# Splitting the experts' weights straight into SBUF, most of them during the expert stage, and summing v on VectorE

## The chip, the cores and the metric

The kernel runs on one core of one Trainium2 chip. Its metric is the device time of one execution in microseconds (us). Three runs of the kernel before took 1385.09, 1393.39 and 1381.79 us, a median of 1385.09. The profile comes from one more execution, which took 1387.81 us.

A core has five engines that run their own instruction streams and meet only at semaphores: TensorE (PE: matmuls, with its weight loads shown as PEld), VectorE (DVE), ScalarE (ACT), GpSimd (POOL) and SyncE (SP, which here only issues DMAs; its instructions show as SPq). An engine that waits on a semaphore holds up everything that stands behind the wait in its stream.

## The reference, cut to what matters

A transformer block: layer norm, then a linear attention and a mixture of experts on the same normalised rows, both added to x.

```python
xn = _layernorm(x)                                   # x: (8, 1024, 256)
x = x + attention(xn) + ffn(xn)

# attention: 16 heads of 16, features relu(normalised q or k @ projection) + 0.1, 64 per head
KV    = einsum('bhsf,bhsd->bhfd', Kp, V)
K_sum = sum(Kp, axis=s)
out   = einsum(Qp, KV) / einsum(Qp, K_sum)           # then @ Wo + bo

# ffn: 8 experts, top 2, capacity 2561 rows per expert
probs = softmax(xf @ router_w.T); k_probs, k_idx = top_k(probs, 2)
h = silu(einsum('ech,ehf->ecf', buf, w1))            # w1: (8, 256, 1024)
out_buf = einsum('ecf,efh->ech', h, w2)              # w2: (8, 1024, 256)
ffn = sum over the two experts of out_buf * k_probs, + xn
```

The kernel does its matmuls in float16 with each float32 operand split into a high half and the rest, in three passes (high by high, high by low, low by high). So every weight of an expert is needed as two float16 parts. "Splitting" is making these two parts: ScalarE writes the high part (a scaled copy, float32 to float16), VectorE the low part (scaled value minus the high part).

The constant 0.1 in the features is taken apart from the relu: besides relu(K)ᵀV the kernel needs the plain sum of v over all tokens of a batch row. v lies in SBUF as 8 tiles of 128 tokens by 256 columns. Adding the 8 tiles to one is "v summed over the tiles"; the result (`vsum`) goes through one matmul with a constant matrix.

## The kernel before, in words

**Attention stage.** It goes over the 8 batch rows (b) in turns. Each engine has its own turn function (`pe_turn`, `act_turn`, `dve_turn`, `pool_turn`, `sp_turn`), written out by hand, and the order of the calls in it is the order of its stream. A turn of b finishes batch row b (key-value sums, query features, division, output projection, router choice, scatter of token numbers into a slot table in DRAM) and prepares row b + 1 (projections, norms, key features). In a turn of b before the change:

- SP loads x of b + 2, stores the normalised rows of b + 1, and moves the weights of expert e = b: four chunks c = 0 to 3 (two of w1, two of w2, each 128 by 1024 float32, 512 KB). `w_load` (L373) brings a chunk into one of two raw buffers, `w_store` (L385) writes the split chunk (512 KB) to the DRAM table `experts_split`.
- ACT and DVE split the chunks: `w_high` (L500, its activation L505) and `w_low` (L1233, its instruction L1236), four times each per turn, two in the middle of the turn between work for the norms and two near its end.
- GpSimd computes the low half of the normalised rows (`x_low`), issues 16 indirect DMAs into the slot table (`scatter`, L1062), refines the inverse norms of the second half (`norm_refine`, L1050 to L1055), and sums v (`v_total`, three additions L1028, L1030, L1032 of 1024, 512 and 256 columns). The DVE's `v_over_norm` (L1271 to L1273) waits for the refined norms. ACT waits for `vsum_ready` before the first query features (`q_relu`, L532), since the scratch of the sum lies under their buffer.

**The seam.** All expert weights stand in the SBUF as `we` (8 times 16 KB per partition) under the buffers of the attention, except the place of expert 0, which is free from the start. SP reloads expert 0 from DRAM before the last turn. After the last turn it waits until all output rows are stored and the tile table is there, and then issues expert 1, the transposes of tile 0, expert 2, the transposes of tile 1 and so on (L491 and L439), each load after the one before has landed.

**Expert stage.** A table of 71 tiles (MT) of 256 rows says which expert each belongs to; tiles come expert by expert, at most 11 and on average about 9 for each. For tile t:

- GpSimd gathers the rows by indirect DMA (L1139), three tiles ahead (`gather(t + 3)` in round t), and adds the finished rows of tile t to the output in DRAM (L1146).
- SP issues two DMA transposes, `rows_turn(t)` (L439), into one of four buffers (XT = 4). They wait for the gather and for the tile four back.
- PE: `hidden(t)` (L953, 48 matmuls of 256 columns, into four PSUM banks), then `expert_out(t - 1)` (L969, 48 more). `hidden(t)` waits for the expert's weights and for the transposed rows.
- ACT: four silus (L642), then the scaling of the output of t - 1 (L652). DVE: `hidden_split(t)`, four pairs of L1488 and L1490, each after its silu.

The semaphore `w_lo` counts the chunks whose low part is written, over all experts (chunk c of expert e is number 4e + c). `w_load` waits on it until its raw buffer is free.

```python
def w_load(sp, e, c):
    ...
    if c >= 2:
        hold(sp, w_lo, e * 4 + c - 1)
    sp.dma_start(dst, src).then_inc(w_in[c % 2], 16)
...
def rows_turn(sp, t):
    sp.wait_ge(rows_in[t % XR], (t // XR + 1) * 32)
    if t >= XT:
        sp.wait_ge(mh_filled, (t - XT) * 4 + 4)
    for a in range(2):
        sp.dma_start_transpose(moe_xT[t % XT][...], xg[:, t % XR, a, :]).then_inc(rows_turned[t % XT], 16)
```

## Time and profile before

| what | value |
|---|---|
| median of 3 runs | 1385.09 us (1381.79 to 1393.39) |
| the profiled execution | 1387.81 us, its span 1386.2 us |
| PE / DVE / ACT / POOL busy | 87% / 61% / 45% / 52% of the span |
| TensorE clock granted, mean | 0.926 of full |
| attention stage, about | from the start to 607 us |
| first hidden matmul of the expert stage | 623.59 us |
| expert stage, about | 623.6 to 1386.2 us, 71 tiles |
| DMA traffic | 133.73 MB, mean 96 GB/s |

The profile page shows two stages with different limits in its 40 slices: in the first 18 slices DVE is the busiest engine and PE has holes; from slice 18 on PE is at 9 tenths throughout, and DVE and ACT are at 3 to 4 and 2 to 3 tenths. The shares over the whole span are means over both. In the rows below, "issue" as the cause of a wait means that the profile shows nothing that the engine waited for; for a PE that waits on a DMA's semaphore it can stand in place of the DMA. A granted clock of 1.00 is 2.4 GHz and 0.50 is 1.2 GHz.

### The profile page before, as it was taken

To read this page: it belongs to the slowest core of one execution; us is meant where nothing else is said; L and a number is where in the kernel's file an instruction comes from. 1 tells how busy PE (TensorE), PEld (TensorE's weight loads), DVE (VectorE), ACT (ScalarE), POOL (GpSimd) and SP (SyncE) were. 2 spreads that over 40 slices of the span, in tenths; PEclk is the share of its full clock that TensorE was granted. 3 is DMA by queue.
4 is the path that set the end of the run, shared out by engine and by line. 5 is a ranking of instruction groups with operands and counts; after the bars stand their busy time and mean duration, and the time that the engine had idled before them with its cause. 6 is when DMAs were issued, how large, how long until landed. Compare 5 with 4: busy or idle time off the path is not lost.

```text
span 1386.2 us, 38134 instructions
## 1 busy us (share of the span) xinstructions
PE 1202.6 (87%) x14334; PEld 976.1 (70%) x14334; DVE 839.0 (61%) x1942; ACT 627.9 (45%) x1108; POOL 715.1 (52%) x660
## 2 busy tenths in 40 slices
PE   4678787878787878439899999999999999999997
PEld 2545464646454546228788888888888888888886
DVE  6789988999998886834344344344344444434432
ACT  4567776777776767323232332333233233233222
POOL 3327272727272727442555555555555555555553
PEclk9889987999998978569999999999999999999998
DMA  4105050606050406079644444444444444444451
GB/s 148 47 33 184 32 184 32 185 32 184 33 184 32 154 32 215 2 226 284 187 78 78 74 72 79 76 69 79 76 73 77 76 77 75 73 74 76 78 73 16
DMA packets 156139, 133.73 MB, mean 96 GB/s; under 512 B 93825, under 2 KB 144258, under 8 KB 154946
## 3 DMA queue, kind: packets, MB, share of 16 engines
q1 hardware_dynamic: 122338, 95.58, 24.2%
q0 software_dynamic: 33632, 35.71, 16.3%
q8 instruction: 129, 2.11, 0.7%
q14 instruction: 40, 0.33, 0.1%
HBM read 61.83 MB, written 52.61 MB: 83 GB/s over the span
## 4 chain that ended last, share of the span: by engine, by line
PE 70%; DVE 18%; issue 5%; ACT 4%; DMA 1%; POOL 1%; SPq 0%; DVEq 0%; ACTq 0%; POOLq 0%
PE bank L953 27%; PE bank L969 26%; DVE area L1342 4%; PE bank L777 3%; PE bank L805 3%; PE bank L836 3%; DVE area L1244 2%; PE bank L822 2%; PE bank L862 2%; PE bank L741 1%; PE bank L716 1%; DVE area L1367 1%; DVE area L1374 1%; DVE area L1236 1%; DVE area L1333 1%
## 5 line engine op out<-in xcount | busy, mean ns | idle before, releaser
L953 PE MATMUL bank<-area 128*128 128x256 f16 x3408 | 388.6, 275 | 21.0 <-DMA area<-xg 17.1
L1488 DVE TENSOR_SCALAR area<-area 128x512 f16<-128x512 f32 x284 | 128.5, 452 | 425.1 <-ACT area L642 421.8
L969 PE MATMUL bank<-area 128*128 x3408 | 383.5, 273 | 0.0
L953 PEld LDWEIGHTS bank<-area 128*128 x3408 | 335.6, 99 | 62.8 <-issue 21.8
L969 PEld LDWEIGHTS bank<-area 128*128 128x128 f16 x3408 | 333.3, 98 | 38.7
L1146 POOL DMA_INDIRECT out_dram<-area,mt x142 | 228.8, 1611 | 236.2 <-ACT area L652 209.7
L1062 POOL DMA_INDIRECT slot_table<-area x128 | 147.4, 1151 | 215.3 <-DVE dump_f L1321 174.4
L642 ACT ACTIVATE area<-bank 128x512 f32<-128x512 f32 x284 | 169.5, 597 | 191.7 <-PE bank L953 191.2
L652 ACT ACTIVATE area<-bank,mt 128x256 f32<-128x256 f32 x142 | 59.5, 470 | 329.5 <-PE bank L969 329.5
L1490 DVE SCALAR_TENSOR_TENSOR area<-area 128x512 f16<-128x512 f32 x284 | 196.7, 693 | 9.8
L1139 POOL DMA_INDIRECT xg<-xn_split,mt x142 | 143.0, 1007 | 45.8 <-issue 42.7
L532 ACT ACTIVATE area<-bank 128x512 f16<-128x512 f32 x128 | 67.1, 603 | 73.9 <-PE bank L836 47.4
L1131 POOL DMA_DIRECT2D mt<-slot_table x71 | 54.0, 760 | 82.5 <-issue 82.5
L716 PE MATMUL bank<-area,w_hl 128*128 128x512 f16 x384 | 90.1, 394 | 1.3 <-ACT area L550 1.3
L1342 DVE SCALAR_TENSOR_TENSOR area<-bank,area 128x512 f16<-128x512 f32 x128 | 79.8, 683 | 11.6 <-ACT area L532 10.7
L836 PEld LDWEIGHTS bank<-area 128*128 128x128 f16 x1536 | 45.0, 106 | 55.6 <-issue 31.5
L836 PE MATMUL bank<-area 128*128 128x34 f16 x1536 | 47.2, 190 | 40.0 <-issue 17.5
L716 PEld LDWEIGHTS bank<-area,w_hl 128*128 128x128 f16 x384 | 37.8, 101 | 46.6 <-issue 7.9
L1023 POOL TENSOR_TENSOR area<-area 128x1024 f16<-128x1024 f32 x16 | 34.9, 2181 | 55.5 <-ACT area L544 55.5
L822 PE MATMUL bank<-area,p_hl 32*128 32x512 f16 x384 | 46.4, 467 | 17.8 <-DVE area L1342 16.0
L777 PE MATMUL bank<-p_hl,area 32*128 32x128 f16 x1536 | 52.3, 236 | 5.8 <-issue 5.8
L741 PEld LDWEIGHTS bank<-w_hl,area 128*128 128x128 f16 x384 | 35.5, 98 | 27.9 <-ACT area L579 7.9
(177 smaller groups left out, 1371.6 us busy)
## 6 DMA issues: line engine op xcount, KB each, us to landing
area<-in_w_dram SPq DMA_DIRECT2D x32, 512.0 KB, 6.0
experts_split<-area SPq DMA_DIRECT2D x32, 512.0 KB, 4.1
area<-experts_split SPq DMA_DIRECT2D x8, 2048.0 KB, 8.0
area<-in_x_dram SPq DMA_DIRECT2D x16, 512.0 KB, 7.1
xn_split<-area SPq DMA_DIRECT2D x16, 512.0 KB, 2.9
out_dram<-area SPq DMA_DIRECT2D x32, 256.0 KB, 5.1
xg<-xn_split,mt POOLq DMA_INDIRECT x142, 2.9
area<-xg SPq DMA_TRANSPOSE x142
```

What stands on the lines that cost most here:

```text
L642: nc.scalar.activation(h32[j].rearrange("p a b -> p (a b)"), big[j][:, :], ACT.Silu, scale=1.0 / R_SCALE).then_inc(mh_silu, 1)
L716: mm = nc.tensor.matmul(big[n][:, :], w_hl[:, wl, k, c0:c0 + P], xT[half][:, xl * KC + k, :], start=(i == 0 and k == 0), stop=(i == 2 and ...
L777: mm = nc.tensor.matmul(big[j][:, c:c + P], k_hl[g // 2][rows_, m, kl, tok:tok + P], p_hl[rows_, pl, m, j * P:(j + 1) * P], start=(i == 0) ...
L836: mm = nc.tensor.matmul(dst[:, p_ * KVW:(p_ + 1) * KVW], rq[:, p_, rl, tl * P:(tl + 1) * P], kv_hl[:, kl, p_, :], start=(i == 0), stop=(i ...
L953: mm = nc.tensor.matmul(big[j][:, i2 * TS:(i2 + 1) * TS], we[:, bass.ds(e * EXPERT + (k * 2048 + wl * 1024 + c * P), P)], moe_xT[t % XT][: ...
L969: mm = nc.tensor.matmul(yb[:, a * D:(a + 1) * D], hT[u % 2][:, c, hl, a * P:(a + 1) * P], we[:, bass.ds(e * EXPERT + off, D)], start=(c == ...
L1062: nc.gpsimd.indirect_dma_start(meta, bass.IndirectOffsetOnAxis(slot_i[:, k, t:t + 1], 0), rec[:, k, t, :], None).then_inc(meta_stored, 16)
L1139: nc.gpsimd.indirect_dma_start(xg[:, t % XR, a, :], None, xs, bass.IndirectOffsetOnAxis(mt[:, u % GRP, a, 0:1], 0)).then_inc(rows_in[t % X ...
L1146: nc.gpsimd.indirect_dma_start(orows, bass.IndirectOffsetOnAxis(mt[:, u % GRP, a, 0:1], 0), y_sb[u % 2][:, a, :], None, bounds_check=last_ ...
L1342: v.scalar_tensor_tensor(rq[:, p_, 1, :], big[n % BIG_BANKS][:, :], 0.0, rq[:, p_, 0, :], ALU.max, ALU.subtract).then_inc(qf_split, 1)
L1488: v.tensor_scalar(hT[u % 2][:, 2 * j:2 * j + 2, 0, :], h32[j], H_SCALE, None, ALU.mult).then_inc(mh_step, 1)
L1490: v.scalar_tensor_tensor(hT[u % 2][:, 2 * j:2 * j + 2, 1, :], h32[j], H_SCALE, hT[u % 2][:, 2 * j:2 * j + 2, 0, :], ALU.mult, ALU.subtract ...
```

## The change

1. The DRAM table `experts_split`, `w_store` and the eight reloads of whole experts are gone. `w_high` and `w_low` write the two parts straight to the expert's place in `we`. The raw buffers move out of the shared area to a place of their own, so that they live through both stages.
2. Only expert 0 is split in the attention stage, one chunk in each of the turns 0 to 3. The 28 chunks of experts 1 to 7 are split in the expert stage, one with each of the tiles 0 to 27: on ACT after the four silus of the tile, on DVE after its `hidden_split`. The loads of these chunks are issued by SP: two in turns 2 and 3, and the other 26 one after each `rows_turn(t)`, t = 0 to 25.
3. `hidden(t)` waits on `w_lo` instead of the reload's semaphore.
4. `v_total` moves from GpSimd to DVE, with the same three additions. It stands behind the normalised rows and ahead of the copy of the key-value sums.
5. SP's waits at the seam (stored output, tile table, stored table of weights) are gone with the reloads; ACT and DVE wait for the stored rows before the expert stage instead.

```diff
         def w_load(sp, e, c):
 ...
-            if c >= 2:
+            if e > 0 or c >= 2:
                 hold(sp, w_lo, e * 4 + c - 1)
             sp.dma_start(dst, src).then_inc(w_in[c % 2], 16)
-
-        def w_store(sp, e, c):
-            dst = ws_rows[bass.ds(e * P, P), c, :]
-            hold(sp, w_lo, e * 4 + c + 1)
-            sp.dma_start(dst, w_st[c % 2].rearrange("p h n -> p (h n)")).then_inc(w_out[c % 2], 16)
 ...
-            w_store(sp, b, 0)
-            w_load(sp, b, 2)
-            w_store(sp, b, 1)
-            w_load(sp, b, 3)
             out_store(sp, b, 0)
             out_store(sp, b, 1)
 ...
             out_store(sp, b, 2)
             out_store(sp, b, 3)
+            if b < 4:
+                w_load(sp, (b + 2) // 4, (b + 2) % 4)
 ...
-            for n in range(2):
-                sp.wait_ge(w_out[n], 16 * 2 * (E - 1))
-            for e in range(E):
-                if e == 1:
-                    sp_turn(sp, B - 1, "tail")
 ...
-                sp.dma_start(we[:, e * EXPERT:(e + 1) * EXPERT],
-                             wsplit[e].rearrange("p c h n -> p (c h n)")).then_inc(experts_in, 16)
-                if e > 0:
-                    rows_turn(sp, e - 1)
-            sp.wait_ge(experts_in, 16 * E)
-            for t in range(E - 1, MT):
+            sp_turn(sp, B - 1, "tail")
+            for t in range(MT):
                 rows_turn(sp, t)
+                if t + 2 < 4 * (E - 1):
+                    w_load(sp, (t + 2) // 4 + 1, (t + 2) % 4)
 ...
             def group(g, first=False, last=False):
                 for u in range(LASTG if last else GRP):
                     silu(act, g * GRP + u, u, first and u == 0)
+                    if g * GRP + u < 4 * (E - 1):
+                        w_high(act, (g * GRP + u) // 4 + 1, u % 4)
                     if not (first and u == 0):
                         y_scale(act, g * GRP + u - 1, u - 1 + GRP, first and u <= 2)
 ...
-            hold(pe, experts_in, e * 16 + 16)
+            hold(pe, w_lo, e * 4 + 4)
 ...
+        def v_total(dve, b):
+
+            wait_read(dve, "prep", "v7", b)
+            wait_read(dve, "attn", "ab3", b - 1) if b > 0 else None
+            cha.link(v.tensor_tensor(vtmp, v32[:, 0:4, 0:D], v32[:, 4:8, 0:D], ALU.add))
+            cha.link(v.tensor_tensor(vtmp[:, 0:2, :], vtmp[:, 0:2, :], vtmp[:, 2:4, :], ALU.add))
 ...
             if body:
                 normalise_rows(dve, b + 1, 0)
                 normalise_rows(dve, b + 1, 1)
+            v_total(dve, b)
             dve.wait_ge(kv_tile_done, (b + 1) * NT)
 ...
-            w_low(dve, b, 0)
-            w_low(dve, b, 1)
             if body:
                 norms(dve, phase, b + 1, 0)
 ...
-            w_low(dve, b, 2)
             out_drain(dve, phase, b, 1, first)
-            w_low(dve, b, 3)
+            if b < 4:
+                w_low(dve, 0, b)
 ...
                     t = g * GRP + u
                     hidden_split(dve, t, u)
+                    if t < 4 * (E - 1):
+                        w_low(dve, t // 4 + 1, t % 4)
```

SP's queue early in the expert stage of the kernel before, where L491 reloads an expert and L439 is a transpose (two per tile, `rows_inN` is the gather of the tile):

```order
L439 DMA_TRANSPOSE area<-xg 128x4x128 [waits rows_in1]
L439 DMA_TRANSPOSE area<-xg 128x4x128
L491 DMA area<-experts_split 128x8192 [waits experts_in]
L439 DMA_TRANSPOSE area<-xg 128x4x128 [waits rows_in2]
L439 DMA_TRANSPOSE area<-xg 128x4x128
L491 DMA area<-experts_split 128x8192 [waits experts_in]
L439 DMA_TRANSPOSE area<-xg 128x4x128 [waits rows_in3]
```

and SP's queue in the expert stage of the changed kernel, where L378 is `w_load` and L421 the transpose, up to the tile after which no chunk is left:

```order
L378 DMA w_raw<-in_w_dram 128x4x256 [waits w_lo]
L421 DMA_TRANSPOSE area<-xg 128x4x128 [waits mh_filled,rows_in1]
L421 DMA_TRANSPOSE area<-xg 128x4x128
L378 DMA w_raw<-in_w_dram 128x4x256 [waits w_lo]
L421 DMA_TRANSPOSE area<-xg 128x4x128 [waits mh_filled,rows_in2]
L421 DMA_TRANSPOSE area<-xg 128x4x128
L421 DMA_TRANSPOSE area<-xg 128x4x128 [waits mh_filled,rows_in3]
L421 DMA_TRANSPOSE area<-xg 128x4x128
```

Before, the transposes stood behind reloads that waited for each other's landing, for the first seven tiles. Now a load that waits on `w_lo` stands between the transposes of one tile and those of the next, for 26 tiles.

DVE's queue at the start of the expert stage of the changed kernel, where L1448 and L1450 are `hidden_split` and L1186 is `w_low`:

```order
L1448 TENSOR_SCALAR area<-area 128x2x256 [waits out_stored1,xs_stored1,xs_stored0,mh_silu,out_stored0,attn_read]
L1450 SCALAR_TENSOR_TENSOR area<-area 128x2x256 [waits mh_step]
L1448 TENSOR_SCALAR area<-area 128x2x256 [waits mh_silu]
L1450 SCALAR_TENSOR_TENSOR area<-area 128x2x256 [waits mh_step]
L1448 TENSOR_SCALAR area<-area 128x2x256 [waits mh_silu]
L1450 SCALAR_TENSOR_TENSOR area<-area 128x2x256 [waits mh_step]
L1448 TENSOR_SCALAR area<-area 128x2x256 [waits mh_silu]
L1450 SCALAR_TENSOR_TENSOR area<-area 128x2x256 [waits mh_step]
L1186 SCALAR_TENSOR_TENSOR area<-w_raw,area 128x1024 [waits w_hi]
```

The low part of a chunk is written after the fourth pair of the tile, which follows the last of the tile's four silus.

## Rows read from the trace of the kernel before

**Rows 1.** Windows: PE, PEld, DVE, ACT, POOL busy (x), PEclk, DMA share, GB/s.

```profile
200.00:270.00 70.00, 55.20 (x908) 37.17 (x903) 60.97 (x167) 49.42 (x85) 34.32 (x36) 0.84 0.33 101
700.00:900.00 200.00, 200.00 (x1835) 179.21 (x1833) 87.18 (x152) 61.30 (x114) 113.81 (x95) 1.00 0.44 75
```

**Rows 2.** Chain of waits around the seam: start us, us, what.

```profile
607.24 1.15 DVE area L1236
...
609.27 4.15 DMA out_dram<-area
...
613.70 0.34 SPq L491
...
615.71 7.64 DMA area<-xg
...
623.59 7.69 PE bank L953 x48
```

**Rows 3.** Timeline: start us, us, engine line op, and idle before with its cause.

```profile
605.42 1.40 POOL L1139 DMA_INDIRECT xg<-xn_split,mt  x1 [0.30 <-issue]
...
707.41 0.69 DVE L1490 SCALAR_TENSOR_TENSOR area<-area 128x512 f16<-128x512 f32 x1
...
900.00 5.40 PE L953 MATMUL bank<-area 128*128 128x256 f16 x48
```

**Rows 4.** Chain of waits, 680 to 711 us, a late tile and the next.

```profile
684.04 3.75 issue
687.79 8.01 PE bank L953 x48
...
701.04 5.24 PE bank L953 x48
```

**Rows 5.** The transposes' line, 676 to 684 us: ns min/median/max, first and last start.

```profile
L439 SPq DMA_TRANSPOSE area<-xg x2: 1196/1229/1262, 682.2 to 683.5; - x2
```

**Rows 6.** Windows of 1 us, no engine shown: PEclk, DMA share, GB/s.

```profile
685.00:686.00 1.00, 1.00 1.10 188
...
687.00:688.00 1.00, 0.50 0.65 111
...
694.00:695.00 1.00, 1.00 1.29 209
```

**Rows 7.** Lines of w_low and w_load: ns min/median/max; landing of w_load.

```profile
L1236 DVE SCALAR_TENSOR_TENSOR area<-area x32: 1210/1218/1519, 103.3 to 607.2; 128x1024 f16<-128x1024 f32 x32
...
L383 SPq DMA_DIRECT2D area<-in_w_dram x32: 427/436/1146, 26.3 to 595.9; - x32
...
DMA to landing us min/median/max: 4.3/6.0/8.3
```

**Rows 8.** DMA issues of the page: KB each, median us from issue to landing.

```profile
xg<-xn_split,mt POOLq DMA_INDIRECT x142, 2.9
...
mt<-slot_table POOLq DMA_DIRECT2D x71, 2.0 KB, 2.2
```

**Rows 9.** Timeline of the turn of b = 3, from slots written to the query features.

```profile
306.02 1.05 POOL L1062 DMA_INDIRECT slot_table<-area  x1 [22.23 <-DVE dump_f L1321]
...
311.45 2.35 DVE L1236 SCALAR_TENSOR_TENSOR area<-area 128x1024 f16<-128x1024 f32 x2
...
312.60 2.02 POOL L1062 DMA_INDIRECT slot_table<-area  x1 [0.30 <-issue]
...
323.43 0.33 DVE L1272 COPY area<-area 128x64 f32<-128x64 f32 x1
...
331.74 1.31 POOL L1050 TENSOR_TENSOR area<-area 128x128 f32<-128x128 f32 x1
...
334.63 0.46 POOL L1050 TENSOR_TENSOR area<-area 128x128 f32<-128x128 f32 x1
...
337.83 0.55 DVE L1271 RECIPROCAL area<-area 128x64 f32<-128x64 f32 x1 [1.68 <-POOL area L1055]
338.42 1.74 DVE L1272 COPY area<-area 128x64 f32<-128x64 f32 x1
```

More of the change, by code:

```diff
@@ L173, in moe_attention @@
         xg = sb("xg", [P, XR, 2, 2 * D], F16)
-        AREA = 16384 + 166528 + 3072
+        AREA = 169600
         EXPERT = 4 * 2 * 1024
         area = sb("area", [P, AREA // 4], F32)
+        w_raw = [sb(f"w_raw{i}", [P, 1024], F32) for i in range(2)]
         cursor = [EXPERT // 2]
@@ L227, in moe_attention @@
         bo_hl = osb[0][0:1, 1, :].bitcast(F16).rearrange("p (h n) -> p h n", h=2)
-        w_raw = [view([1024], F32) for _ in range(2)]
-        w_st = [view([2, 1024], F16) for _ in range(2)]
         bn = view([NT, 6], F32)
@@ L322, in moe_attention @@
         w_hi, w_lo = sem("w_hi"), sem("w_lo")
-        w_out = [sem(f"w_out{i}") for i in range(2)]
         dve_prep, dve_attn, dve_table = sem("dve_prep"), sem("dve_attn"), sem("dve_table")
         tab_ready = sem("tab_ready")
-        experts_in = sem("experts_in")
         meta_in = sem("meta_in")
@@ L417, in sp_turn @@
                 xs_store(sp, b + 1, 1)
-            w_store(sp, b, 0)
-            w_load(sp, b, 2)
-            w_store(sp, b, 1)
-            w_load(sp, b, 3)
             out_store(sp, b, 0)
             out_store(sp, b, 1)
-            w_store(sp, b, 2)
-            if body:
-                w_load(sp, b + 1, 0)
-            w_store(sp, b, 3)
-            if body:
-                w_load(sp, b + 1, 1)
             out_store(sp, b, 2)
             out_store(sp, b, 3)
+            if b < 4:
+                w_load(sp, (b + 2) // 4, (b + 2) % 4)
         def rows_turn(sp, t):
@@ L474, in _, with w_high @@
             sp_turn(sp, B - 2, "body", x_next=False)
-            for n in range(2):
-                sp.wait_ge(w_out[n], 16 * 2 * (E - 1))
-            for e in range(E):
-                if e == 1:
-                    sp_turn(sp, B - 1, "tail")
-                    for n in range(2):
-                        sp.wait_ge(w_out[n], 16 * 2 * E)
-                    wait_read(sp, "attn", "out3", B - 1)
-                    for n in range(2):
-                        sp.wait_ge(out_stored[n], 16 * 2 * B)
-                    sp.wait_ge(meta_stored, 16 * TOPK * NT * B)
-                    sp.wait_ge(tab_ready, 1)
-                if e > 0:
-                    sp.wait_ge(experts_in, 16 * e)
-                sp.dma_start(we[:, e * EXPERT:(e + 1) * EXPERT],
-                             wsplit[e].rearrange("p c h n -> p (c h n)")).then_inc(experts_in, 16)
-                if e > 0:
-                    rows_turn(sp, e - 1)
-            sp.wait_ge(experts_in, 16 * E)
-            for t in range(E - 1, MT):
+            sp_turn(sp, B - 1, "tail")
+            for t in range(MT):
                 rows_turn(sp, t)
-        def w_high(act, e, c, first=False):
+                if t + 2 < 4 * (E - 1):
+                    w_load(sp, (t + 2) // 4 + 1, (t + 2) % 4)
+        def w_high(act, e, c):
             hold(act, w_in[c % 2], (e * 2 + c // 2 + 1) * 16)
-            if not (first and c < 2):
-                hold(act, w_out[c % 2], (e * 2 + c // 2) * 16)
-            nc.scalar.activation(w_st[c % 2][:, 0, :], w_raw[c % 2], ACT.Copy, scale=R_SCALE).then_inc(w_hi, 1)
+            nc.scalar.activation(we_parts[:, e, c, 0, :], w_raw[c % 2][:, :], ACT.Copy, scale=R_SCALE).then_inc(w_hi, 1)
         def qk_read_half(act, b, half, n0=0, n1=4):
@@ L579, in oT_copy, with act_turn @@
                 nc.scalar.copy(oT[:, 2 * j:2 * j + 2], src).then_inc(attn_taken, 1)
-        def act_turn(act, b, phase, first=False):
+        def act_turn(act, b, phase):
             body = phase == "body"
@@ L603, in act_turn @@
                 xT_copy(act, phase, b + 1, 1)
-            w_high(act, b, 0, first)
-            w_high(act, b, 1, first)
             if body:
@@ L679, in _ @@
             k_relu(act, 0, 1)
-            act_turn(act, 0, "body", first=True)
+            act_turn(act, 0, "body")
             for b in range(1, B - 1):
@@ L1274, in v_over_norm @@
                             rnf.broadcast_to([P, HT, H, HD]), ALU.mult).then_inc(vp_ready, 1)
+        def v_total(dve, b):
[3 more added lines that the diff above has]
+            cha.link(v.tensor_tensor(vtmp[:, 0:2, :], vtmp[:, 0:2, :], vtmp[:, 2:4, :], ALU.add))
+            if b > 0:
+                wait_read(dve, "attn", "vsum", b - 1)
+            v.tensor_tensor(vsum[:, :, 0:HD], vtmp[:, 0, :].rearrange("p (h d) -> p h d", h=H),
+                            vtmp[:, 1, :].rearrange("p (h d) -> p h d", h=H), ALU.add).then_inc(vsum_ready, 1)
         def choose(dve, b):
```

28 lines of the change are left out of this document (7 added, 21 removed).

## The prediction

> **What bounds the kernel now.** I read the windows first, because the shares of the page are means over two stages. In the attention stage DVE is busy 60.97 of 70 us, PE 55.20, ACT 49.42, POOL 34.32. In the expert stage PE is busy 200.00 of 200 us at a granted clock of 1.00, DVE 87.18 and ACT 61.30 [rows 1]. So work taken off DVE can be worth time in the first stage, and DVE and ACT have room for more in the second. Room is not the question there, though: PE is full, so whatever makes it wait once per tile is paid in full. I therefore read next what PE needs for each tile, and when the changed queues can deliver it. The chain of waits around the seam and around one late tile gives the prices, the timeline and the lines' own views give the durations.
>
> **The expert stage.** Splitting a chunk costs ACT about as long as a low part costs DVE, 1.22 us [rows 7]; by itself that is hidden, since both engines are idle over half of each tile [rows 1]. The place of the load in SP's queue is not. `w_load` after `rows_turn(t)` has number t + 6 and waits for w_lo of t + 5, and that count is reached by the `w_low` of tile t itself (4 chunks of expert 0, plus t + 1). Behind the waiting load stand the transposes of tile t + 1, and PE's `hidden(t + 1)` waits for them. `w_low(t)` in turn comes after the whole `hidden_split(t)`, which needs the end of `hidden(t)`. So there is now a loop from one tile to the next:
>
> - `hidden(t)` runs 5.24 us at full clock, 8.01 us in the one tile that came after a stall [rows 4].
> - From its end to the end of `hidden_split`: 701.04 + 5.24 = 706.28, and the last piece ends at 707.41 + 0.69 = 708.10 [rows 3, 4], so 1.82 us. ACT splits its part beside that.
> - `w_low` takes 1.22 us, and the load's issue 0.43 us [rows 7].
> - Then the two transposes are issued. Their price from issue to PE's start is seen once in the trace: a tile late for another reason had its first transpose issued at 682.2 [rows 5], and PE started at 687.79 [rows 4], so 5.57 us.
>
> From the end of `hidden(t)` to the start of `hidden(t + 1)` that is 1.82 + 1.22 + 0.43 + 5.57 = 9.04 us. Only one thing runs on PE in it, `expert_out(t - 1)`, 5.24 us. A stall of 3.8 us is left in each tile, and it is almost the stall of that late tile, 3.75 us [rows 4]. After it the granted clock went from 1.00 (2.4 GHz) at 685 to 0.50 (1.2 GHz) at 687 and was 1.00 again at 694 [rows 6]; that is why `hidden` took 8.01 us. As the stall is the same, I take the same for every tile: a period of 8.01 + 9.04 = 17.05 us.
>
> How many: the loads stand after tiles 0 to 25, so the 26 intervals from `hidden(0)` to `hidden(26)` have this period, 443.3 us. Before, they took 900.00 - 623.59 = 276.4 us [rows 2, 3]. **+166.9 us.** From tile 27 on nothing is in the way, and the rest runs as before. GpSimd's gathers run three tiles ahead and the slower tiles only give them more time; the adds of the last tile fall into the stall, as they did at the late tile.
>
> The bounds of the transposes' price: from below, the second is issued 1.23 us after the first [rows 5], and the smallest DMA of the page takes 2.2 us from issue to landing [rows 8], so 3.4 us. From above, a load of 512 KB now stands just ahead of them. It lands 6.0 us after its issue at the median [rows 7], and at the seam, where a reload stood ahead, the rest of the way to PE was short: transposes landed at 623.35, PE started at 623.59 [rows 2]. If the transposes come through 1.9 us after the load has landed, it is 7.9 us from the load's issue instead of 6.0. I stay with 5.57 us, because the late tile is the nearest case, and take the rest into the range.
>
> The Trainium skill (DMA: Bandwidth & Descriptors, Anatomy of one DMA) gives a fixed cost of about 2.0 us and 436 GB/s for the rest, fitted on GpSimd's path; for the second transpose of 128 KB that would be 1.23 + 2.0 + 0.3 = 3.5 us as an estimate in place of 5.57. By it the stall would be some 1.7 us, a period of about 12.2 us at full clock and 1,407 us in all. The same page (Rules for kernel authors) asks to issue a DMA early and wait late; the change does the opposite to the transposes.
>
> **The seam.** Before, the last `w_low` ends at 608.39, the output stores follow, their landing is waited for, and expert 1's reload goes out at 613.70; the transposes land behind it at 623.35 and PE starts at 623.59 [rows 2]. Now the stores are not waited for and there is no reload. The second gather of tile 0 is issued by 605.42 + 1.40 and lands 2.9 us later [rows 3, 8], at 609.7; plus 5.57 us, PE starts at 615.3. **-8.3 us** (between -6 if the stores hold the transposes up by some 2 us, and -10 if these are quicker).
>
> **The turns.** Four `w_low` of 1.22 us leave DVE in each turn (three in turns 0 to 3), and three additions come: 1024, 512 and 256 columns, by the price per column of L1236 2.1 us, with the two waits between them about 2.3 us [rows 7]. Neither is simply the gain or the cost, because in each turn DVE waits for GpSimd: the refined norms come at 337.83, and DVE had been idle for 1.68 us [rows 9]. This path begins with the first scatter at 306.02 and lasts 31.8 us. What is taken off DVE before it only lengthens the wait. But the two engines disturb each other: a scatter that took 1.05 us took 2.02 under the pair of `w_low`, and L1050 took 1.31 us instead of 0.46 under another one; DVE's copy L1272 took 1.74 us instead of 0.33 while GpSimd added up v [rows 9]. So the GpSimd path shortens by 1.0 us in every turn and by 0.85 more where the last `w_low` has gone (turns 4 to 6), and DVE gets 1.4 us back behind it and some 0.4 in `choose`. Against the 2.3 us of additions, which stand ahead of the key-value copy and so delay `vsum_ready`, ACT's query features and PE's, I get -0.5 us in turns 0 to 3 and -1.4 in turns 4 to 6, and since PE's own path sheds the pair of 2.35 us [rows 9] I take **-1.5 us for each of the 7 body turns, -10.5 us**. Bounds: +0.9 a turn if nothing but the copy is recovered (+6), and -3.5 if all of DVE's relief counts (-25). In the last turn DVE waits for PE at this place, so the additions cost nothing there; should that wait go, they cost 2.3 us once.
>
> **Sum**, against the profiled execution's own 1387.8 us (span 1386.2): 1387.8 + 166.9 - 8.3 - 10.5 = 1535.9. The profiled run is 2.7 us above the median of the three, so 1533.2 on the median's scale. **1,533 us.**
>
> **The rivals.**
>
> 1. *The clock stays at 2.4 GHz through the stalls.* Then `hidden` keeps 5.24 us, the period is 14.28 us, +94.9 us instead of +166.9: 1,461 us; with part of the tiles slowed, up to 1,500. For it: a stall of 3.8 us is only 27% of such a period. Against it: the one such stall in the trace did bring the clock down [rows 4, 6].
> 2. *The load ahead counts in full.* Period 8.01 + 3.04 + 7.9 = 18.95 us, +216: 1,583 us. For it: at the seam the transposes came out behind the reload [rows 2]. Against it: the load is a quarter of that, and the transposes need time to be issued anyway.
> 3. *The transposes are quick*, 3.4 us. The stall is 1.6 us, the clock stays, the period is 12.1 us, +39: 1,405 us. Against it: the late tile. The Trainium skill's fixed cost, above, would lead to this case.
> 4. *The other side: faster.* SP's stop ends under `expert_out`, and PE never sees it; then the seam and the turns are all there is, 1,366 us, down to 1,352 with the turns' upper bound. It decides at the transposes' price: 1.82 + 1.22 + 0.43 leave 5.24 - 3.47 = 1.8 us for them to reach PE. The lowest price I can build from rows is 3.4 us. That the waits are not as I read them (the load's raw buffer free a tile earlier) would give the same time; the counts say otherwise.
>
> **Chances.** Forecast 0.63 (its own range 1,502 to 1,572: period 16.4 to 17.9 us, turns -25 to +6), rival 1 0.15, rival 2 0.12, rival 3 0.06, rival 4 0.04. The range of 8 in 10 takes in the forecast's, most of rival 1 and the lower part of rival 2: 1,465 to 1,578. About 1% is what a measurement of this kernel can tell from no change. Faster by over 1%: rival 4, 0.04. Within 1%: 0.01, for a price of the transposes just above the limit. Slower: the rest, 0.95.
>
> **What would show it.** Right: between tiles 1 and 26 PE idles some 4 us before L953's counterpart, the period there is near 17 us and 10.48 us from tile 27 on; SP's transposes are issued 0.4 us after each load, 3.5 us after `hidden`'s end; the clock alternates, mean about 0.8 in that stretch and 1.00 after it. `hidden(0)` starts about 19 us earlier, near 605. DVE's copy L1272 is back at 0.33 us in every turn, GpSimd's busy share falls. Wrong: PE at 9 tenths from the seam on, or transposes issued before `w_low` of the tile before, would make the sum fall by its largest term. A turn over 69 us would say that the additions on DVE cost more than the relief brings.

## The result: 1,464.3 us, slower by 5.6%

The changed kernel took 1464.31 us (median of 4 runs, 1458.86 to 1467.49), the kernel before 1385.28 us beside it. The ratio is 1.0558, with an interval of 1.0500 to 1.0615. The direction and the place of the loss were as forecast; the 1,533 us were 69 us too many, and the range's low end of 1,465 was missed by 0.7 us.

The profiled execution took 1467.49 us (span 1465.2, mean granted clock 0.922). I read the windows first, as before; columns as in [rows 1].

```profile
200.00:270.00 70.00, 54.43 (x927) 36.83 (x928) 62.04 (x177) 45.62 (x80) 29.41 (x32) 0.89 0.17 55
700.00:900.00 200.00, 162.68 (x1378) 138.57 (x1376) 81.75 (x131) 59.69 (x101) 85.62 (x71) 0.94 0.45 92
1000.00:1100.00 100.00, 100.00 (x919) 89.64 (x917) 44.70 (x78) 32.09 (x60) 57.86 (x48) 1.00 0.48 76
```

The attention stage looks as before. From 700 to 900 us PE is busy 162.68 of 200 us, where it was full before [rows 1], and from 1000 us on it is full again. So the loss lies between the seam and tile 26, as the sum had it. The same window cut from `hidden(0)` to `hidden(26)` gives its two parts; the first row is the kernel before, the second the changed one.

```profile
623.59:900.00 276.41, 272.49 (x2449) 241.75 (x2450) 118.86 (x208) 83.49 (x153) 144.55 (x120) 0.98 0.53 116
```

```profile
610.47:977.21 366.74, 290.20 (x2448) 246.90 (x2449) 147.19 (x234) 108.84 (x181) 148.34 (x122) 0.94 0.44 91
```

The same 26 tiles take 90.3 us more. PE's idle time grew from 3.9 to 76.5 us, that is 72.6 us, and its busy time by 17.7 us, which is matmuls at the lower clock. The chain of waits shows what a tile looks like now (L915 is `hidden`, L931 `expert_out`).

```profile
751.06 2.84 issue
753.90 6.73 PE bank L915 x48
760.63 5.24 PE bank L931 x48
765.87 2.46 issue
768.33 5.43 PE bank L915 x48
```

Every tile stalls, as forecast, but tiles 2 to 25 by 2.5 to 3.2 us, 2.7 on average, instead of 3.8, and `hidden` mostly takes 5.43 us, not 8.01 [rows 4]. Eight of these 24 tiles are slower (6.73 us here; 8.3 and 7.1 us at 696 and 712), as are tiles 1 and 26, after longer stalls. The timeline of one such loop shows each link of it (L1186 is `w_low`, L378 the load, L421 the transposes, L1096 the adds to the output):

```profile
762.36 1.22 DVE L1186 SCALAR_TENSOR_TENSOR area<-w_raw,area 128x1024 f16<-128x1024 f32 x1
763.61 0.34 SPq L378 DMA_DIRECT2D w_raw<-in_w_dram  x1
764.05 2.53 SPq L421 DMA_TRANSPOSE area<-xg  x2
767.02 1.64 POOL L1096 DMA_INDIRECT out_dram<-area,mt  x1 [7.17 <-ACT area L612]
768.33 1.93 PE L915 MATMUL bank<-area 128*128 128x256 f16 x16 [2.46 <-issue]
```

`w_low` ends, the load is issued, the transposes 0.44 us behind it, and PE starts 4.28 us after the first transpose. Over the 26 tiles this last piece takes 4.21 to 5.05 us, 4.45 on average. The prediction had 5.57.

**The seam**, in the chain of waits around it (L1346 writes the last rows of the attention):

```profile
602.28 0.70 DVE area L1346
603.00 0.37 SPq L398
603.42 1.35 SPq L421
604.81 5.42 DMA area<-xg
610.47 2.75 PE bank L915 x12
```

From the end of the last output row to `hidden(0)` it is 7.5 us. Before it was 623.59 less the start of `w_low` at 607.24 [rows 2], 16.4 us. That is -8.9 us, where -8.3 was forecast. This one profile is long here, as seam_waits below shows: the same piece takes 5.7 to 6.1 us in most of the kernels that follow.

**The attention stage** ends at 602.97 us, before at 607.23: -4.3 us instead of -10.5. The sum of what is measured: +90.3 from `hidden(0)` to `hidden(26)`, +1.8 from there on (1.7 of it `hidden(26)` itself, which still runs at the lower clock), -8.9, -4.3 = +78.9 us, and the spans differ by 79.0.

### The profile page after: what moved, and what is told of

Its sections match the earlier page's. It is cut to its first block, busy times and chain, and to the rows that moved or that the text cites. A ratio compares the mean times of both kernels' runs of the same rounds, so it can differ in the third digit from the quotient of the medians.

```text
span 1465.2 us, 38073 instructions
## 1 busy us (share of the span) xinstructions
PE 1221.1 (83%) x14334; PEld 980.8 (67%) x14334; DVE 853.3 (58%) x1966; ACT 628.4 (43%) x1108; POOL 668.3 (46%) x636
## 3 DMA queue, kind: packets, MB, share of 16 engines
q1 hardware_dynamic: 116578, 62.02, 16.4%
## 4 chain that ended last, share of the span: by engine, by line
PE 63%; DVE 14%; issue 9%; ACT 8%; POOL 4%; DMA 1%; SPq 0%; DVEq 0%; ACTq 0%; POOLq 0%
PE bank L915 27%; PE bank L931 25%; DVE area L1303 3%; PE bank L798 3%; PE bank L678 2%; ACT area L476 2%; ACT area L478 1%; PE bank L784 1%; POOL slot_table L1014 1%; DVE area L1172 1%; PE bank L703 1%; DVE area L1152 1%; DVE area L1231 1%; ACT area L538 1%; ACT area L543 1%
## 5 line engine op out<-in xcount | busy, mean ns | idle before, releaser
L915 PE MATMUL bank<-area 128*128 128x256 f16 x3408 | 404.0, 281 | 84.8 <-issue 76.5
L915 PEld LDWEIGHTS bank<-area 128*128 x3408 | 341.6, 101 | 140.1 <-issue 92.2
L1448 DVE TENSOR_SCALAR area<-area 128x512 f16<-128x512 f32 x284 | 127.4, 448 | 478.9 <-ACT area L602 476.7
L931 PE MATMUL bank<-area 128*128 x3408 | 383.5, 273 | 0.0
L1096 POOL DMA_INDIRECT out_dram<-area,mt x142 | 228.5, 1609 | 335.6 <-ACT area L612 309.4
L931 PEld LDWEIGHTS bank<-area 128*128 128x128 f16 x3408 | 333.5, 98 | 38.5
L1014 POOL DMA_INDIRECT slot_table<-area x128 | 140.7, 1099 | 214.4 <-DVE dump_f L1282 174.0
L1450 DVE SCALAR_TENSOR_TENSOR area<-area 128x512 f16<-128x512 f32 x284 | 196.7, 693 | 9.8
L1089 POOL DMA_INDIRECT xg<-xn_split,mt x142 | 144.6, 1018 | 44.8 <-issue 42.7
L496 ACT ACTIVATE area<-bank 128x512 f16<-128x512 f32 x128 | 67.1, 603 | 91.2 <-PE bank L798 46.1
L985 POOL TENSOR_TENSOR area<-area 128x1024 f16<-128x1024 f32 x16 | 40.6, 2540 | 96.7 <-ACT area L508 96.7
L476 ACT ACTIVATE area<-bank,bqk_w 128x512 f32<-128x512 f32 x64 | 44.4, 694 | 31.6 <-PE bank L678 31.4
L1194 DVE SCALAR_TENSOR_TENSOR area<-bank,bqk_w,area 128x512 f16<-128x512 f32 x64 | 46.3, 746 | 19.6 <-ACT area L478 19.6
```

Of the source, the lines that this page charges most:

```text
L476: nc.scalar.activation(sq[:, side, m, :], big[n][:, :], ACT.Square, bias=bqk_w[:, side, m:m + 1]).then_inc(qk_squared, 1)
L915: mm = nc.tensor.matmul(big[j][:, i2 * TS:(i2 + 1) * TS], we[:, bass.ds(e * EXPERT + (k * 2048 + wl * 1024 + c * P), P)], moe_xT[t % XT][: ...
L931: mm = nc.tensor.matmul(yb[:, a * D:(a + 1) * D], hT[u % 2][:, c, hl, a * P:(a + 1) * P], we[:, bass.ds(e * EXPERT + off, D)], start=(c == ...
L1014: nc.gpsimd.indirect_dma_start(meta, bass.IndirectOffsetOnAxis(slot_i[:, k, t:t + 1], 0), rec[:, k, t, :], None).then_inc(meta_stored, 16)
L1089: nc.gpsimd.indirect_dma_start(xg[:, t % XR, a, :], None, xs, bass.IndirectOffsetOnAxis(mt[:, u % GRP, a, 0:1], 0)).then_inc(rows_in[t % X ...
L1096: nc.gpsimd.indirect_dma_start(orows, bass.IndirectOffsetOnAxis(mt[:, u % GRP, a, 0:1], 0), y_sb[u % 2][:, a, :], None, bounds_check=last_ ...
```

## The experiments

Two figures stand in the table beside each time: the end of the attention stage (end of the last output row of the profiled execution) and the length of the rest of its span. Both in us. Ratios are against the kernel before on the same chip.

| kernel | time | ratio, interval | attention stage ends | the rest |
|---|---|---|---|---|
| before | 1385.28 | | 607.23 | 779.0 |
| changed | 1464.31 | 1.0558, 1.0500 to 1.0615 | 602.97 | 862.2 |
| load_late | 1364.82 | 0.9857, 0.9819 to 0.9895 | 598.78 | 761.5 |
| turn_first | 1423.84 | 1.0287, 1.0244 to 1.0330 | 601.00 | 818.1 |
| w_low_twice | 1540.25 | 1.1120, 1.1077 to 1.1162 | 599.77 | 937.9 |
| split_early | 1382.35 | 0.9958, 0.9933 to 0.9982 | 599.93 | 780.5 |
| split_early_no_adds | 1368.48 | 0.9858, 0.9802 to 0.9915 | 601.75 | 765.5 |
| seam_waits | 1461.12 | 1.0543, 1.0498 to 1.0589 | 600.07 | 859.0 |
| v_early | 1449.48 | 1.0466, 1.0423 to 1.0508 | 591.14 | 856.0 |
| v_pool | 1452.60 | 1.0485, 1.0441 to 1.0529 | 594.90 | 856.1 |
| before_v_dve | 1398.99 | 1.0104, 1.0072 to 1.0135 | 616.68 | 780.0 |
| late_v_early | 1357.84 | 0.9798, 0.9738 to 0.9858 | 591.12 | 762.4 |
| late_v_pool | 1358.06 | 0.9789, 0.9730 to 0.9847 | 594.63 | 761.9 |

The fourth column shows its own spread: seven kernels have the turns of the changed kernel unaltered, and their stage ends between 598.8 and 603.0 us, 600.6 on average. A single profile of it is good to some 2 us.

### load_late: the load three tiles later

Each load stands three tiles further back in SP's queue and waits for the `w_low` of three tiles ago, so its raw buffer is nearly always free already. SP waits for it once in the stage (5.4 us, at the first one), far ahead of PE, and no tile is held up.

```diff
                 rows_turn(sp, t)
-                if t + 2 < 4 * (E - 1):
-                    w_load(sp, (t + 2) // 4 + 1, (t + 2) % 4)
+                if 3 <= t < 4 * E - 3:
+                    w_load(sp, (t + 3) // 4, (t + 3) % 4)
```

> The changed kernel, with each chunk's load three tiles further back in SP's queue: behind rows_turn(t) stands the load that waits for the w_low of tile t - 3. Nothing else is moved. Theory (the loop over SP's queue costs the stage its time): the transposes are issued long before they are needed, the tile period in the first 26 tiles goes from 14.1 to 10.5 us, and the kernel takes 1464 - 26 x 3.6 = about 1370 us, below the kernel before (1385). Rival (the loads themselves, 512 KB per tile, or the splitting on ACT and DVE, disturb the tiles): the period stays over 12 us and the time over 1410 us.

Measured: 1364.82 us. The window of 700 to 900 us:

```profile
700.00:900.00 200.00, 200.00 (x1834) 179.13 (x1833) 110.22 (x173) 80.74 (x134) 114.56 (x96) 1.00 0.56 122
```

PE is full, with all the splitting beside it: DVE is busy 110 of 200 us and ACT 81. So neither the work of the splits nor the traffic of the loads costs anything here, and the whole loss of this stage comes from where one DMA stands in SP's queue. The rest of the span is 17.5 us shorter than that of the kernel before. 10.5 us of it are the seam, where PE starts 5.8 us after the last row instead of 16.4, and 7.0 us are tiles 0 to 25 (269.4 us from `hidden(0)` to `hidden(26)` for 276.4), which had stalls and a lower clock in the kernel before too [rows 4].

### turn_first: the transposes ahead of the same wait

The wait for `w_low` of the tile before stays, but the load is issued behind the transposes instead of ahead of them.

```diff
+                if 1 <= t <= 4 * (E - 1) - 2:
+                    sp.wait_ge(w_lo, t + 4)
                 rows_turn(sp, t)
-                if t + 2 < 4 * (E - 1):
-                    w_load(sp, (t + 2) // 4 + 1, (t + 2) % 4)
+                if 1 <= t <= 4 * (E - 1) - 2:
+                    w_load(sp, (t + 1) // 4 + 1, (t + 1) % 4)
```

> The changed kernel, with SP waiting at the same place for the same count, but issuing the transposes of tile t + 1 ahead of the load instead of behind it. If the load ahead of the transposes is what they wait for, the way from w_low's end to PE's start falls from about 4.9 us by the 0.4 us of its issue and by what its bytes hold the transposes up, up to 1.3 us more: 1464 - 26 x 0.45 to 1.8 = 1417 to 1452 us. If only the issue counts, 1450 to 1453 us. In both the stall remains; if the wait for w_low were not the cause, the time would not move.

Measured: 1423.84 us. The chain of waits (L917 `hidden`, L933 `expert_out`):

```profile
707.85 1.67 issue
709.52 5.51 PE bank L917 x48
715.03 5.24 PE bank L933 x48
720.27 1.67 issue
721.94 5.43 PE bank L917 x48
```

With nothing ahead of them the transposes take 3.9 to 4.2 us from issue to PE's start, 3.97 on average. From tile 2 on the stall is 1.6 to 2.0 us, the period 12.4 us, and the clock stays up; only the first two `hidden` are slow. Against the changed kernel that is 0.44 us for the load's issue, 0.5 us for the load under way beside the transposes, and the later slow tiles, which are gone. 26 times 0.9 us and 17.7 us make 42 of the 44 us by which the rest of the span is shorter; 1.6 us more lie in the seam. The other 57 us, down to load_late, are the wait itself.

### w_low_twice: a stall of the size that was predicted

Each `w_low` of the expert stage is done twice, the first time into a spare tile. That adds 1.22 us to the loop and makes the stall 3.6 to 4.2 us, around the 3.8 that the prediction had for the changed kernel.

```diff
             def w_low(dve, e, c):
 ...
+            if e > 0:
+                v.scalar_tensor_tensor(spare[:, :], w_raw[c % 2][:, :], R_SCALE, we_parts[:, e, c, 0, :],
+                                       ALU.mult, ALU.subtract)
```

> The changed kernel, with one more VectorE instruction of the same shape ahead of each w_low of the expert stage, into a spare buffer: 1.22 us more in the loop, so that the stall of each tile is 3.8 us, the size that the prediction had, instead of 2.6. Theory of the prediction (a stall of this size brings the clock down and the next hidden takes 8.0 us, as at the late tile before): period 17.05 us, 1464 + 26 x 2.9 = about 1540 us, and 8 us for nearly every hidden. Rival (the clock falls only now and then): 26 x 1.22 = 32 us more, about 1496 us, with most hiddens at 5.4 us.

Measured: 1540.25 us. The chain of waits (L916 `hidden`, L932 `expert_out`), and the window:

```profile
720.67 3.72 issue
724.39 8.06 PE bank L916 x48
732.46 5.24 PE bank L932 x48
737.70 3.68 issue
741.37 8.10 PE bank L916 x48
```

```profile
700.00:900.00 200.00, 155.10 (x1112) 124.21 (x1111) 78.05 (x115) 47.31 (x80) 71.77 (x60) 0.80 0.39 79
```

Now every `hidden` takes 7.7 to 8.2 us, the granted clock is 0.80 on average and the period is 17.0 us: the tile that the prediction drew, to 0.1 us, and a total within 7 us of its 1,533. So the prediction's loop and its clock were right for the stall that it assumed. 1.22 us more of work in the loop cost 75.7 us in the rest of the span, or 2.9 us for each of 26 tiles. From `hidden(0)` to `hidden(26)` PE's idle time grew by 1.0 us a tile and its busy time, at the lower clock, by 1.9 us.

### split_early and split_early_no_adds: what stretches the transposes

In split_early the chunk of weights is split first in each tile: on ACT `w_high` stands ahead of the silu, on DVE `w_low` ahead of `hidden_split`. That takes the 1.82 us of `hidden_split`, and the wait for `hidden` itself, out of the loop.

```diff
-                    silu(act, g * GRP + u, u, first and u == 0)
                     if g * GRP + u < 4 * (E - 1):
                         w_high(act, (g * GRP + u) // 4 + 1, u % 4)
+                    silu(act, g * GRP + u, u, first and u == 0)
 ...
-                    hidden_split(dve, t, u)
                     if t < 4 * (E - 1):
                         w_low(dve, t // 4 + 1, t % 4)
+                    hidden_split(dve, t, u)
```

> The changed kernel, SP's queue untouched, but in each tile ACT writes the chunk's high part ahead of its silus and DVE the low part ahead of hidden_split, so the count that SP waits for is reached before hidden(t) ends. If the loop runs through hidden_split, PE does not wait and the time is that of the kernel with late loads, about 1370 us. If it is SP's queue order alone or the loads' traffic that costs, the time stays near 1464 us. If the work ahead of the silus and the splits delays them, something in between: up to 1 us per tile, 1396 us.

Measured: 1382.35 us (median of ten runs, 1370.80 to 1384.08), which is in between. The expectation put such a time down to delayed silus and splits, and the trace shows another cause: about every second tile has its 10.5 us, the others stall by 0.3 to 2.0 us, and there the transposes are slow. One of these in the timeline (of L1096 only the second half of the pair is in the window):

```profile
739.01 1.75 POOL L1096 DMA_INDIRECT out_dram<-area,mt  x1 [0.30 <-issue]
739.47 3.13 SPq L421 DMA_TRANSPOSE area<-xg  x2
...
741.06 1.05 POOL L1089 DMA_INDIRECT xg<-xn_split,mt  x1 [0.30 <-issue]
742.41 1.05 POOL L1089 DMA_INDIRECT xg<-xn_split,mt  x1 [0.30 <-issue]
...
748.31 1.93 PE L915 MATMUL bank<-area 128*128 128x256 f16 x16 [1.95 <-issue]
```

The transposes are issued at 739.47, with the adds to the output (L1096) just ahead of them and the gathers (L1089) just behind, and PE starts 8.84 us later. The same two instructions took 3.9 us in turn_first. To see which neighbour does it, the second kernel writes 16 columns of each row to a scratch table in place of the adds; its output lacks the experts' part.

```diff
-                    nc.gpsimd.indirect_dma_start(orows, bass.IndirectOffsetOnAxis(mt[:, u % GRP, a, 0:1], 0), ...
-                                                 compute_op=ALU.add).then_inc(added, 16)
+                    pool.dma_start(sink[u % GRP, a], y_sb[u % 2][:, a, 0:16]).then_inc(added, 16)
```

> The split of the hidden rows is issued a tile earlier, as in the kernel at 1382.35 us, and the indirect adds of an expert's rows to the output are left out: 16 columns of each are written to a scratch table in their place, so the output lacks the experts' part. There, every second tile still waited 1.6 to 1.9 us, because its transposes took 6.8 to 9.0 us beside the adds. Theory (the adds stretch the transposes): the transposes take 3.8 to 4.8 us in every tile, no tile waits over 0.3 us, the period is 10.5 us, and the time is 1363 to 1369 us. Rival (the 512 KB load of the weights stretches them, not the adds): transposes stay at 6.5 us and over in every second tile, and the time is 1379 to 1385 us.

Measured: 1368.48 us, inside the theory's time, but by part of its mechanism. No stall is over 0.9 us now. Where PE still waits by over 0.3 us, the transposes take 7.2 to 8.0 us, so the theory's 3.8 to 4.8 us were wrong. In the tiles that waited in both kernels, from tile 9 on, they had taken 8.1 to 8.8 us, 0.9 us more on average. In tiles 4, 7, 17, 21 and 26, where hardly a wait is left, they are shorter by 1.1 us or more. So the adds account for 1 us and more, if not in each tile (in tile 6 the transposes are 0.5 us longer without them).

What stretches the transposes for the rest isn't shown. Beside them are the 512 KB load just ahead, the gathers and the small writes in place of the adds. In the changed kernel the same load stands just ahead and they take 4.45 us, so the load by itself isn't enough. No run takes the gathers away.

### seam_waits: the wait for the stored rows put back

SP waits again, ahead of tile 0's transposes, until the output rows are stored. The reloads stay out.

```diff
+            for n in range(2):
+                sp.wait_ge(out_stored[n], 16 * 2 * B)
```

> The changed kernel, with SP waiting for the last stores of the output before the transposes of tile 0, as the kernel before did. The seam was 8.9 us shorter after the change. If the wait for the stores was worth its 4.15 us and the reload ahead of the transposes the other 4.7, the time is 1464 + 4 = 1468 us; if the reload was all of it, 1464 us; if the stores were all of it, 1473 us. The first hidden's start in the trace tells it better than the time.

Measured: 1461.12 us, not to be told from the changed kernel by its time. The chain:

```profile
599.38 0.70 DVE area L1348
...
600.10 2.97 DMA out_dram<-area
...
603.12 1.31 SPq L421
...
604.48 2.82 DMA area<-xg
...
607.54 8.36 PE bank L917 x48
```

From the end of the last row to PE's start it is 7.5 us, as in the profile of the changed kernel. That looks as if the wait cost nothing, but the changed kernel's profile is at the long end of a spread. The nine other kernels here that have neither reload nor wait take 5.7 to 7.2 us, seven of them under 6.2, as load_late does with its last row ending at 598.78:

```profile
599.22 10.59 SPq L421 DMA_TRANSPOSE area<-xg  x8
...
604.62 12.82 PE L915 MATMUL bank<-area 128*128 128x256 f16 x96 [6.57 <-DMA area<-xg]
```

With the wait the transposes are issued 2.6 us later. Without it they travel beside the stores and take 5.2 to 7.1 us to PE's start instead of 4.42, so that the wait is worth nothing in one profile and some 1.6 us in most. More than that a single profile with the wait doesn't say.

Nor is the rest, 8.9 us from the kernel before to this one, all reload. From the landing of the last store to PE it is 4.5 us here and was 10.2 before (613.42 to 623.59 [rows 2]): 5.7 us, for the reload ahead of the transposes. The other 3.2 us lie ahead of that landing. The last output store went out 1.5 us later after the last row, because the `w_low` of the last chunk [rows 2] and the store of its table part (L388) stood ahead of it, and it took 4.6 us from issue to landing instead of 3.0. The kernel before:

```profile
608.41 0.34 SPq L388
```

### v_early, v_pool, before_v_dve: the sum of v

v_early keeps the additions on DVE but puts them a piece earlier, behind `choose` and ahead of the normalised rows. v_pool puts them back on GpSimd in the changed kernel. before_v_dve moves only them to DVE in the kernel before.

```diff
# v_early, in dve_turn
             choose(dve, b)
+            v_total(dve, b)
             if body:
                 normalise_rows(dve, b + 1, 0)
                 normalise_rows(dve, b + 1, 1)
-            v_total(dve, b)
```

```diff
# v_pool, in pool_turn (and the reverse in before_v_dve)
+            v_total_pool(pool, b + 1)
# in dve_turn
-            v_total(dve, b)
```

> The changed kernel, with the three additions of v on VectorE moved ahead of the normalised rows instead of behind them. In the changed kernel the second addition took 2.50 us instead of about 0.65 while GpSimd computed x_low, and the three took 4.2 us in all. Theory (they collide with x_low): here they run before x_low starts and take 2.3 us, each body turn is 1.9 us shorter, about 1464 - 13 = 1451 us. Rival (the turn is bound elsewhere, by PE's own path): under 3 us gained, 1461 us or more.

> The changed kernel with v summed on GpSimd as before the change; the direct split stays. Theory (the additions on VectorE cost 4.2 us a turn and give back only 1.8 us of undisturbed VectorE work): 2.4 us a turn less, 1464 - 17 = 1447 us. Rival, the prediction's balance (2.3 us against 1.8): 1464 - 4 = 1460 us or more.

> The kernel before with only v's sum moved to VectorE, at the changed kernel's place. By the same theory 2.4 us a turn more, up to 1386 + 17 = 1403 us; by the prediction's balance 0.5 us a turn more, 1389 us.

Measured: 1449.48, 1452.60 and 1398.99 us. A part of the first two gains isn't theirs: the rest of the span, where nothing was altered, is 6 us shorter than in the one profile of the changed kernel. The attention stage alone says: v_early -9.5 us against the seven kernels' mean, v_pool -5.7, and before_v_dve +9.4 us against the kernel before. All have the expected sign, and each is 27% to 66% smaller than the theory's.

The rows of one turn (b = 3) show why the place matters. First the changed kernel, where L1230, L1231 and L1234 are the additions, L985 is GpSimd's `x_low` and L496 ACT's query features:

```profile
344.86 1.22 DVE L1230 TENSOR_TENSOR area<-area 128x1024 f32<-128x1024 f32 x1
344.87 3.19 POOL L985 TENSOR_TENSOR area<-area 128x1024 f16<-128x1024 f32 x1 [7.18 <-ACT area L508]
346.11 2.49 DVE L1231 TENSOR_TENSOR area<-area 128x512 f32<-128x512 f32 x1
348.64 0.42 DVE L1234 TENSOR_TENSOR area<-area 128x256 f32<-128x256 f32 x1
...
349.10 2.06 ACT L496 ACTIVATE area<-bank 128x512 f16<-128x512 f32 x4 [4.20 <-DVE area L1234]
```

Then v_early:

```profile
335.11 1.22 DVE L1230 TENSOR_TENSOR area<-area 128x1024 f32<-128x1024 f32 x1
336.36 0.69 DVE L1231 TENSOR_TENSOR area<-area 128x512 f32<-128x512 f32 x1
337.08 0.43 DVE L1234 TENSOR_TENSOR area<-area 128x256 f32<-128x256 f32 x1
...
340.02 2.13 POOL L985 TENSOR_TENSOR area<-area 128x1024 f16<-128x1024 f32 x1 [9.50 <-ACT area L508]
340.65 2.06 ACT L496 ACTIVATE area<-bank 128x512 f16<-128x512 f32 x4 [0.60 <-PE bank L784]
```

In the changed kernel the three additions take 4.2 us instead of 2.4. The second takes 2.49 us instead of 0.69, and `x_low` 3.19 instead of 2.13, since both engines set off at the same moment. ACT waits 4.20 us for the end of it. Moved forward, they end before `x_low` begins, `x_low` has its 2.13 us, and ACT no longer waits for them. The times in the changed kernel fit turns, not shares: L985 ends 1.98 us after L1230 has ended at 346.08, about its own 2.13 us, and L1231 ends 0.54 us after L985 has. The Trainium skill (SBUF — State Buffer, Who interferes with whom) gives this as a rule: a DVE operation with two SBUF inputs and a GpSimd operation that reads SBUF take the ports they share in turn, the later one waits. The trace agrees, with 1.1 us lost on one engine and 1.8 on the other.

### late_v_early and late_v_pool: what the changes are worth in their right place

Both edits of load_late and of v_early (or v_pool) together.

> This joins two edits already measured one at a time: the load of the next expert's weights is issued for t + 3 at the place where it stood before the change (as in the kernel at 1364.82 us), and the three additions of v stand right behind the v/norm divisions of the piece before (as in the kernel at 1449.48 us, 14.8 us under the changed kernel). Theory (the two losses lie in different stages and are independent): 1364.8 - 14.8 = 1350 us, between 1346 and 1354; every tile of the expert stage at 10.48 us. Rival (the turns' gain came only because the expert stage then began at another moment, so it isn't there once the stage has no loss): 1362 to 1367 us. What it leads to: under 1355, both parts of the change pay once their place is right, and this is faster than the kernel before by about 35 us.

> As the kernel beside it, but the additions of v are put back on GpSimd in three instructions. With GpSimd they were worth 11.7 us against the changed kernel in the turns. Theory (independent losses): 1364.8 - 11.7 = 1353 us, between 1349 and 1357, some 3 us above the kernel with the additions moved forward on VectorE. Rival: GpSimd bounds the turns, so it comes out over 1360 us.

Measured: 1357.84 and 1358.06 us, about 2% faster than the kernel before, but 8 and 5 us over what the theory had for each. It had added gains taken from medians of the stalling kernel, whose expert stage varies by some 6 us. The stage's own figures add up: 761.5, 762.4 and 761.9 us for the rest in the three kernels with the late load, and -7.7 and -4.2 us at the end of the attention stage against load_late. So the two parts are independent, and the two kernels, 0.2 us apart, can't be told from each other.

## Why the prediction was wrong in size and right in kind

**The step that failed is the transposes' price, 5.57 us from issue to PE's start.** It came from one tile of the trace before, a tile that was late for another reason [rows 4, 5]. In the changed kernel the price is 4.45 us, and 3.97 us with no load ahead. In the timeline of the kernel before, the late tile's transposes have the adds of an earlier tile (L1146) right beside them, while in the changed kernel these go out after them (767.02 against 764.05):

```profile
682.22 2.50 SPq L439 DMA_TRANSPOSE area<-xg  x2
682.33 1.65 POOL L1146 DMA_INDIRECT out_dram<-area,mt  x1 [0.30 <-issue]
684.28 1.59 POOL L1146 DMA_INDIRECT out_dram<-area,mt  x1 [0.30 <-issue]
687.79 2.53 PE L953 MATMUL bank<-area 128*128 128x256 f16 x11 [3.75 <-issue]
```

No load stood ahead of the late tile's transposes, so the tile is to be set beside turn_first: 5.57 less 3.97 is 1.6 us. The adds were worth 1 us and more in the pair split_early and split_early_no_adds. That they made the late tile late by 1.6 us is thus supported by size and place, but not shown: a gather also goes out at 686.17, and there was no experiment on that tile. The prediction had even looked at the adds, and placed them in the stall "as they did at the late tile"; it didn't ask whether the tile's own price held them already.

**What 1.1 us did.** It is paid twice. The stall falls from 3.8 to 2.7 us, and with it goes most of the clock's fall. At 3.6 us and over the clock fell for every tile (w_low_twice, period 17.0 us), at 2.5 to 3.2 us for 8 of 24 (14.1 us on average), at 1.6 to 2.0 us for none (turn_first, 12.4 us). So 26 tiles cost 90.3 us instead of 166.9, of which 72.6 us are stalls and 17.7 us clock. Of the 76.6 us that were forecast too many, 27.5 are idle time of PE, which is 26 times 1.1, and 49.1 are `hidden`, written at 8.01 us and 6.12 us on average. w_low_twice brings both back with 1.22 us of work, and so shows that they hang together.

**Rival 1** had 1,461 us by another way, the clock staying up through stalls of 3.8 us. Its time is right and its mechanism isn't: w_low_twice has those stalls, and the clock fell in each. A time that fits is no evidence for the case that gave it. **Rival 2**, the load counting in full, is out: the load ahead cost 0.44 us of issue and 0.5 us of delay. **Rival 3** had 3.4 us and 1,405 us. The least price measured, with no load ahead, is 3.9 us (turn_first). The Trainium skill's fixed cost (DMA: Bandwidth & Descriptors, Anatomy of one DMA) had led to 3.5 us; it is 0.4 us short of that, and 0.9 us short behind the load. **Rival 4** needed the transposes to reach PE in 1.8 us, which none did.

**The loop** was right link by link: 26 tiles, the load 0.4 us ahead of the transposes, `w_low` of 1.22 us behind the split, and full speed from tile 27 on.

**The seam** came out at -8.9 us for -8.3, and that is in part luck. The prediction let the transposes start with the landing of a gather, 2.5 us after the last row, and take 5.57 us. In the changed kernel's profile they start 0.45 us after the last row and take 7.05; in seven of the ten kernels with this seam they take 5.2 to 5.7 us, and the seam gives -10.5.

**The turns** were forecast at -10.5 us and gave -4.3 in the profile of the changed kernel, -6.6 on the mean of seven. v_pool parts the sum. With v left on GpSimd the stage ends 12.3 us earlier than before; the prediction had 14.0 us for that, since its -10.5 holds additions of 2.3 us a turn against 1.8 us won back on DVE, 3.5 us net in seven turns. The additions in fact took back 5.7 us. So the relief was right within the 2 us that a single profile is good for: GpSimd's path of turn 4 is 1.9 us shorter where 1.85 was written, and the copy at L1222 takes 0.23 us for 0.33. The cost was not: the additions were set at 2.3 us and took 4.2, because I looked for what runs beside the operations that leave, and not beside those that come.

## What to carry to other kernels

Before moving an instruction into an in-order queue, ask of the wait that it brings along what stands behind it, and count the loop that it closes; here the same loads, three tiles later, turned +79 us into -20. A price taken from one odd tile can hold whatever made the tile odd, so look at its neighbours in the queues first. A part that comes out right can hold two errors that cancel, as the seam did. Where a stall is near a size that brings TensorE's clock down, the clock multiplies it (here 1.22 us of work cost 2.9 us a tile), so give the result for both sides of it.

## What the runs showed of the hardware

- Two DMA transposes of a tile, from the first's issue to the matmul that reads them: 3.9 to 4.2 us with nothing ahead of them, 4.2 to 5.1 us behind a load of 512 KB. In the two split_early kernels, 7.2 to 8.0 us with a load ahead and gathers beside them (where PE waited by over 0.3 us), and 8.1 to 9.0 us with the adds to DRAM as well (where it waited by over 1 us).
- The clock has no sharp edge in these rows: it fell after each stall of 3.6 us and over, after none of 1.6 to 2.0 us, and in between after some: 8 of 24 stalls of 2.5 to 3.2 us, with stalls of 2.60 us among the 8 and of 3.18 us among the others.
- PE's first `hidden` of the stage is slow in every kernel here (7.69 us in the one before), and the second in most of the changed ones. In load_late, where no wait follows, the first two `hidden` ran from 604.62 to 617.45 us, 12.8 us for what takes 10.5 at full clock.
